# Layer 0 attention with key chunks taken two by two, softmax sums of two head pairs in one step, a bias moved to GpSimd, and the arms of the branch exchanged

### What is the reference?

```
# x (16, 512, 128); mod = silu(c) @ wmod, split into sa, ca, ga, sb, cb, gb
h = layernorm(x) * (1 + ca) + sa
sim  = einsum('bhid,bhjd->bhij', q, k) * 64 ** -0.5      # q, k, v = h @ Wq, Wk, Wv, 8 heads
out  = einsum('bhij,bhjd->bhid', softmax(sim), v)
x = x + ga * (out @ Wout + bout)
h = layernorm(x) * (1 + cb) + sb
best = argmax(softmax(h @ w_gate)); gate = its probability
# a token keeps its gate only if it is among the first CAP=100 of its expert, over all batches in order
x = x + gb * gate * kept * (h @ w_expert + b_expert)
# layer 1: the same frame, attention with relative bias, then
# out = sum_e cw_e * (silu(x @ w_gate_e) * (x @ w_up_e)) @ w_down_e
```

### What was edited?

In layer 0 the step list of a pair becomes: scores of chunks 0 and 1; value products 2 and 3 of the pair before; two maxima; scores 2 and 3; two maxima; value products 0 and 1; transposed maxima; projection. Side steps hang on spots "a" to "e". The sums of two pairs are held side by side in `PS` and multiplied with ones in four products of 32 output columns each, one `z0` for two pairs, and the reciprocal, its spread and its transposes likewise go once for two pairs. The expert bias of layer 0, until now a product of one row with ones on TensorE, is multiplied by its gate and added on GpSimd. Layer norm scratch exists twice. The last expert of the first own batch goes into `O` instead of `Y`. The short list is now the arm of `If`, the long one that of `Else`. The split weights `ws` lie over `w0` to make room.

```diff
     def after0(k, at):
 
-        chosen = [("gate0",)] if k >= first else [("count",)]
-        between = {(1, 0): [("out0",), ("ln", 1)], (1, 1): [("lnb", 1)], (1, 2): [("ht", 1)], (1, 3): chosen,
-                   (2, 0): [("pos",)] if k >= first else [], (2, 1): [("full",)] if k == EARLY - 1 else []}
+        between = {(1, 0): [("out0",), ("ln", 1)], (1, 1): [("lnb", 1)], (1, 2): [("ht", 1)], (1, 3): [("gate0",)],
+                   (2, 0): [("pos",)]}
         for s in between.get(at, ()):
             add(k, *s)
 
-    def before0(k, at):
-
-        between = {(1, 1): [("load",)], (1, 3): [("ln", 0)], (2, 0): [("scb",)],
-                   (2, 1): [("lnb", 0)], (2, 2): [("ht", 0)], (2, 3): [("gates",), ("xp",)]}
-        for s in between.get(at, ()):
+    def before1(k, at):
+
+        for s in {(2, 0): [("ln", 2)], (2, 1): [("lnb", 2)], (2, 2): [("ht", 2)]}.get(at, ()):
             add(k, *s)
 
-    def before1(k, at):
-
-        for s in {(2, 0): [("ln", 2)], (2, 1): [("lnb", 2)], (2, 2): [("ht", 2)]}.get(at, ()):
+    def between0(k, at):
+
+        if k == first:
+            table = {(0, "e"): [("out0",), ("ln", 1)], (1, "b"): [("lnb", 1)], (1, "c"): [("ht", 1)],
+                     (1, "e"): [("gate0",)], (2, "b"): [("pos",), ("ln", 2)], (2, "c"): [("lnb", 2)],
+                     (2, "d"): [("ht", 2)]}
+        else:
+            table = {(0, "e"): [("out0",), ("ln", 1)], (1, "c"): [("lnb", 1)], (1, "e"): [("ht", 1)],
+                     (2, "a"): [("count",)], (3, "a"): [("full",)] if k == EARLY - 1 else []}
+        for s in table.get(at, ()):
+            add(k, *s)
+
+    def opening0(k, at):
+
+        for s in {(0, "a"): [("load",)], (1, "d"): [("ln", 0)], (2, "a"): [("scb",), ("lnb", 0)],
+                  (2, "c"): [("ht", 0)], (3, "a"): [("gates",), ("xp",)]}.get(at, ()):
             add(k, *s)
...
             maxima, turned = ahead(k, p)
             prev = (k, p - 1) if p else (k - 1, PAIRS - 1)
-            for jc in range(NC):
-                add(k, "sc0", p, jc)
-                if jc:
-                    add(k, "sum0", p, jc)
-                elif prev[0] >= 0:
-                    add(prev[0], "pv0", prev[1], NC - 1)
-                if p == jc == 0 and k:
-                    add(k, "v0", 0)
-                    add(k, "v0", 1)
-                if jc:
-                    add(k, "pv0", p, jc - 1)
-                if k == 0 and (p, jc) in ((1, 0), (2, 0)):
-                    add(0, "init", 2 + p)
-                if jc == 1 and prev[0] >= 0:
-                    add(prev[0], "z0", prev[1])
-                if jc == 1 and 0 < PAIRS * k + p <= E1:
-                    add(k, "expert", PAIRS * k + p - 1)
-                if jc in (1, 2):
-                    n = len(maxima) // 2
-                    steps.extend(maxima[n * (jc - 1):n * jc])
-                if jc == 3:
-                    steps.append(turned)
-                    if prev[0] >= 0:
-                        add(prev[0], "zt", prev[1])
-                    project(k, p)
+            n = len(maxima) // 4
+
+            def beside(spot):
                 if k:
-                    after0(k - 1, (p, jc))
+                    between0(k - 1, (p, spot))
                 if k < last:
-                    before0(k + 1, (p, jc))
-                else:
-                    before1(first, (p, jc))
+                    opening0(k + 1, (p, spot))
+
+            add(k, "sc0", p, 0)
+            add(k, "sc0", p, 1)
+            add(k, "sum0", p, 1)
+            beside("a")
             if prev[0] >= 0:
-                add(prev[0], "rz0", prev[1])
+                if p % 2 == 0:
+                    add(prev[0], "z0", prev[1] // 2)
+                add(prev[0], "pv0", prev[1], 2)
+                add(prev[0], "pv0", prev[1], 3)
+                if p % 2 == 0:
+                    add(prev[0], "zt", prev[1] // 2)
+            if k == 0 and p in (1, 2):
+                add(0, "init", 2 + p)
+            if 0 < PAIRS * k + p <= E1:
+                add(k, "expert", PAIRS * k + p - 1)
+            steps.extend(maxima[:2 * n])
+            beside("b")
+            add(k, "sc0", p, 2)
+            add(k, "sc0", p, 3)
+            add(k, "sum0", p, 2)
+            add(k, "sum0", p, 3)
+            if prev[0] >= 0 and p % 2 == 0:
+                add(prev[0], "rzb", prev[1] // 2)
+            steps.extend(maxima[2 * n:])
+            beside("c")
+            if prev[0] >= 0 and p % 2 == 0:
+                add(prev[0], "rz0", prev[1] // 2)
+            if p == 0 and k:
+                add(k, "v0", 0)
+                add(k, "v0", 1)
+            add(k, "pv0", p, 0)
+            add(k, "pv0", p, 1)
+            steps.append(turned)
+            beside("d")
+            project(k, p)
+            beside("e")
...
             def sum0(ph, p, jc):
 
                 t = ph.k
                 pool.wait_ge(p0_up.sem, p0_up.at(ph.path, t, NC * p + jc))
+                ps = PS[:, p % 2, :, :]
                 if jc == 1:
-                    pool.wait_ge(z0_ps.sem, z0_ps.at(ph.path, t, p - 1))
-                    pool.tensor_tensor(PS[:, :, :], Pt[:, 0, :, :], Pt[:, 1, :, :], ALU.add
-                                       ).then_inc(ps0_up.sem, 1)
+                    pool.wait_ge(z0_ps.sem, z0_ps.at(ph.path, t, p // 2 - 1))
+                    pool.tensor_tensor(ps, Pt[:, 0, :, :], Pt[:, 1, :, :], ALU.add).then_inc(ps0_up.sem, 1)
                 else:
                     pool.wait_ge(ps0_up.sem, ps0_up.at(ph.path, t, 3 * p + jc - 2))
-                    pool.tensor_tensor(PS[:, :, :], PS[:, :, :], Pt[:, jc, :, :], ALU.add
-                                       ).then_inc(ps0_up.sem, 1)
+                    pool.tensor_tensor(ps, ps, Pt[:, jc, :, :], ALU.add).then_inc(ps0_up.sem, 1)
+
+            def gate0(ph):
+
+                if ph.first:
+                    pool.wait_ge(s_small, 160)
+                pool.tensor_tensor(gbe, gates[:, ph.par, 1, :], be[:, :], ALU.mult).then_inc(pool_a.sem, pool_a.add())
+                pool.wait_ge(pool_a.sem, pool_a.n)
+                pool.wait_ge(y0_up.sem, y0_up.at(ph.path, ph.k))
+                pool.tensor_tensor(nrm[:, :, :], nrm[:, :, :], gbe.unsqueeze(1).broadcast_to([P, NC, D]), ALU.add
+                                   ).then_inc(yb_up.sem, 1)
...
-            def z0(ph, p):
-                act.wait_ge(z0_ps.sem, z0_ps.at(ph.path, ph.k, p))
-                act.wait_ge(o0_up.sem, o0_up.at(ph.path, ph.k, p - 1))
-                act.activation(rz0, unit(ph, "z0", p)[:, 0, :], COPY).then_inc(zc_up.sem, 1)
-
-            def zt_step(ph, p):
-
-                act.wait_ge(rz_up.sem, rz_up.at(ph.path, ph.k, p))
-                act.activation(rzb.rearrange("p (b c) -> p b c", c=QR),
-                               rzs[:, :].unsqueeze(2).broadcast_to([P, S // QR, QR]), COPY).then_inc(rzb_up.sem, 1)
+            def z0(ph, m):
+                act.wait_ge(z0_ps.sem, z0_ps.at(ph.path, ph.k, m))
+                act.wait_ge(rz_up.sem, rz_up.at(ph.path, ph.k, m - 1))
+                act.activation(zrow[:, :], unit(ph, "z0", m)[:, 0, :], COPY).then_inc(zc_up.sem, 1)
+
+            def rzb_step(ph, m):
+
+                act.wait_ge(rz_up.sem, rz_up.at(ph.path, ph.k, m))
+                act.wait_ge(rzt_up.sem, rzt_up.at(ph.path, ph.k, m - 1))
+                act.activation(rzb[:, :, :].rearrange("p a (b c) -> p (a b) c", c=QR),
+                               rzs[:, :, :].rearrange("p a b -> p (a b)").unsqueeze(2)
+                               .broadcast_to([P, 2 * S // QR, QR]), COPY).then_inc(rzb_up.sem, 1)
...
-            def zt_step(ph, p):
-
-
-                t = ph.k
-                dve.wait_ge(zc_up.sem, zc_up.at(ph.path, t, p))
-                dve.transpose(zt, rz0).then_inc(A.sem, A.add())
-                dve.wait_ge(A.sem, A.n)
-                dve.wait_ge(rzb_up.sem, rzb_up.at(ph.path, t, p - 1))
-                dve.reciprocal(rzs[:, :], zt[:, ::QR]).then_inc(rz_up.sem, 1)
-
-            def rz0_step(ph, p):
-
-                t, o = ph.k, pairs_out[(PAIRS * ph.k + p) % len(pairs_out)]
-                dve.wait_ge(rzb_up.sem, rzb_up.at(ph.path, t, p))
-                dve.transpose(rz0, rzb).then_inc(A.sem, A.add())
-                dve.wait_ge(A.sem, A.n)
-                dve.wait_ge(oc0_up.sem, oc0_up.at(ph.path, t, p))
-                dve.tensor_tensor(o, o, rz0, ALU.mult).then_inc(o0_up.sem, 1)
+            def zt_step(ph, m):
+
+
+                t = ph.k
+                dve.wait_ge(zc_up.sem, zc_up.at(ph.path, t, m))
+                dve.transpose(zt, zrow[:, :]).then_inc(A.sem, A.add())
+                dve.wait_ge(A.sem, A.n)
+                dve.wait_ge(rzb_up.sem, rzb_up.at(ph.path, t, m - 1))
+                dve.reciprocal(rzs[:, :, :], zt[:, ::QR].unsqueeze(1).broadcast_to([P, 2, S // QR])
+                               ).then_inc(A.sem, A.add())
+                dve.wait_ge(A.sem, A.n)
+                for a in range(2):
```

(113 more changed lines are left out.)

19 lines of the change are left out of this document (9 added, 10 removed).

### What did one profiled run look like?

How to read it: one execution, slowest core, us unless ns; L and a number is a source line. 1 busy time by engine, 2 the same in 40 slices (tenths; PEclk the granted TensorE clock), 3 DMA queues, 4 the chain that set the end, 5 groups by cost and what they waited for, 6 DMA issues and landing times.

```text
span 603.5 us, 8748 instructions; the slowest of 8 cores (596.7 to 603.5 us)
## 1 busy us (share of the span) xinstructions
PE 564.6 (94%) x3180; PEld 355.0 (59%) x3180; DVE 374.9 (62%) x683; ACT 337.1 (56%) x508; POOL 265.9 (44%) x220
## 2 busy tenths in 40 slices
PE   6899999999999799999989899999999988899996
PEld 6544455555545455444546445457667676788885
DVE  4557846784678356867673865894734366645455
ACT  4356655666575445546543456767466565546652
POOL 3156743674366245364201012405333444556663
PEclk8799999999999899899987799999999998989999
DMA  7209530000000000000000000000000000000000
GB/s 181 63 2 264 173 89 1 1 18 0 2 2 1 5 1 2 0 1 2 0 2 1 1 1 0 2 1 1 1 1 1 2 0 1 9 10 2 1 0 18
DMA packets 11027, 12.98 MB, mean 22 GB/s; under 512 B 1345, under 2 KB 8802, under 8 KB 10978
## 3 DMA queue, kind: packets, MB, share of 16 engines
q1 hardware_dynamic: 10978, 12.34, 7.3%
HBM read 11.79 MB, written 0.55 MB: 20 GB/s over the span
## 4 chain that ended last, share of the span: by engine, by line
PE 64%; DVE 17%; issue 8%; ACT 6%; POOL 2%; DMA 1%; SPq 0%; POOLq 0%; ACTq 0%; DVEq 0%
PE ring L1310 39%; PE O L1310 12%; PE Y L1310 9%; DVE nm L1183 3%; DVE nm L1056 3%; PE Y L1406 2%; ACT nrm L827 2%; DVE st L1028 1%; DMA Pt<-wqkv 1%; POOL rstd L731 1%; ACT th L949 1%; DVE acc L1280 1%; DVE th L1258 1%; DVE qk L1050 1%; PE ring L1581 1%
## 5 line engine op out<-in xcount | busy, mean ns | idle before, releaser
L787 POOL TENSOR_TENSOR hs<-hs,th 128x512 f32<-128x512 f32 x64 | 93.3, 1458 | 103.0 <-DVE th L1258 102.9
L1310 PE MATMUL O<-Pt,V 128*64 128x512 f32 (+1 forms) x512 | 105.9, 629 | 0.0
L855 ACT ACTIVATE Pt<-ring 128x1024 f32<-128x1024 f32 x64 | 65.4, 1023 | 61.5 <-PE ring L1310 60.1
L1258 DVE SCALAR_TENSOR_TENSOR th<-th,ring 128x512 f32<-128x512 f32 x64 | 44.0, 687 | 83.4 <-ACT th L949 83.3
L1056 DVE TENSOR_REDUCE nm<-ring 128x2 f32<-128x1024 f32 x64 | 75.3, 1220 | 31.3 <-PE ring L1310 31.1
L1310 PE MATMUL ring<-qk 64*128 64x512 f32 x512 | 83.8, 436 | 6.4 <-DVE qk L1050 3.2
L918 ACT ACTIVATE Pt<-ring 128x1024 f32<-128x1024 f32 x64 | 65.1, 1024 | 43.5 <-PE ring L1310 43.3
L1183 DVE TENSOR_REDUCE nm<-ring 128x2 f32<-128x1024 f32 x64 | 76.0, 1220 | 20.8 <-PE ring L1310 20.6
L745 POOL TENSOR_TENSOR PS<-PS,Pt 128x1024 f32<-128x1024 f32 x32 | 76.3, 2385 | 16.3 <-ACT Pt L855 15.3
L1310 PEld LDWEIGHTS ring<-qk 64*128 64x128 f32 x512 | 44.3, 189 | 54.0 <-issue 29.7
L946 ACT ACTIVATE hs<-ring 128x512 f32<-128x512 f32 x64 | 38.2, 597 | 67.2 <-PE ring L1310 67.2
(11 more groups left out here) (194 smaller groups left out, 793.1 us busy)
## 6 DMA issues: line engine op xcount, KB each, us to landing
wgu<-wgu SPq DMA_DIRECT2D x8, 512.0 KB, 9.7
wd<-wd SPq DMA_DIRECT2D x8, 256.0 KB, 10.1
biasd<-tabx SPq DMA_DIRECT2D x1, 2048.0 KB, 10.8
xin<-x SPq DMA_DIRECT2D x4, 256.0 KB, 2.7
Pt<-wqkv SPq DMA_DIRECT2D x1, 768.0 KB, 7.3
Pt<-wmod SPq DMA_DIRECT2D x2, 256.0 KB, 5.0
out<-acc SPq DMA_DIRECT2D x4, 128.0 KB, 1.8
wgate<-wmod SPq DMA_DIRECT2D x2, 128.0 KB, 7.2
```

What stands on the lines that cost most here:

```text
L787: pool.tensor_tensor(hs[:, turn(ph, n), :], hs[:, turn(ph, n), :], th[:, n % 2, :], ALU.mult).then_inc(hs_up.sem, 1)
L855: act.activation(Pt[:, jc, :, :], unit(ph, "sc0", p, jc)[:, :, :], EXP, scale=SCALE0).then_inc(p0_up.sem, 1)
L1258: dve.scalar_tensor_tensor(th[:, n % 2, :], th[:, n % 2, :], 1.0, unit(ph, "gu", n)[:, 0, :], ALU.add, ALU.mult).then_inc(gs_up.sem, 1)
L1310: return pe.matmul(o, lhsT, rhs, start=start, stop=stop, **k)
```

### What were the times without the change?

| | value |
|---|---|
| time before, median of 3 runs | 603.55 us (602.13 to 604.08) |
| the profiled execution's own time | 605.24 us |
| span of the profiled (slowest) core | 603.5 us |
| spans of the 8 cores | 596.7 to 603.5 us |
| busy TensorE (PE) / VectorE (DVE) / ScalarE (ACT) / GpSimd (POOL) | 94% / 62% / 56% / 44% |
| batch in full flow of layer 0, 135 to 195 us: PE / DVE / ACT / POOL busy | 58.84 / 40.28 / 36.67 / 31.81 us of 60 |
| share of the chain of waits that ended last: PE / DVE / issue / ACT / POOL | 64% / 17% / 8% / 6% / 2% |

### Faster or slower?

Slower: a run takes 0.89% more time than it did.

| | before | after |
|---|---|---|
| median, all runs of both (6 each) | 604.6 us | 609.34 us |
| ratio after / before | | 1.0089, 95% interval 1.006 to 1.0117 |
| span of the profiled core | 603.5 us | 609.0 us |
| the profiled execution's own time | 605.24 us | 611.03 us |
| busy PE / DVE / ACT / POOL | 94 / 62 / 56 / 44% | 89 / 63 / 54 / 44% |

A forecast was written before the change was run, and what follows sets the result against it. The prediction took TensorE to bound layer 0. Savings of 7.7 us (sums), 3.3 us (bias) and 3 us (second normalization) made 14 us, less 2 us for new waits: 591.5 us, range 582 to 601 us.

The forecast's parts named there:

- What leaves TensorE's queue counts almost in full: Layer 0, batch in full flow: TensorE busy 58.84 of 60 us, next engine 40.28, so work removed there saves almost its length.
- new waits of the grouped order: Layer 0: 2 us taken off the 14 us gain, as two score products in a row want two free ring tensors.
- The sums, 7.7 us: Layer 0 products with ones: four narrow ones side by side serve two pairs in one's time, saving 2 x 0.96 us a batch.
- lose work: DVE and ScalarE shed half of the sum copies and first transposes, but are off the path; no gain counted.
- The bias, 3.3 us: Layer 0 expert bias: its 0.41 us TensorE product, four times in each own batch, moves to GpSimd, saving 3.3 us.
- The second normalization, 3 us: Layer 0: ScalarE waits there, delaying an exponential and stalling TensorE about 1 us; later placement, with fewer product changes, saves 3 us.
- The branch and the last expert in O: Exchanged arms of the branch and last expert's output in O: worth under 1 us by themselves.
- The way to the other side: Layer 0: narrow products don't overlap, TensorE waits 0.6 us more in each of 16 pairs: 607 us; slower by over 0.3%: 0.12.

### Why was the prediction wrong?

The prediction was 591.5 us (582 to 601) and faster; measured were 609.34 us and 0.9% slower.

The main cause of the outcome: the new order of the steps, with the sums of two pairs at once, makes the engines wait for one another. TensorE's idle time from the first exponential of layer 0 into layer 1 rose from 9.5 to 33.0 us. With both undone and the rest of the change kept, that idle time was 7.8 us, the kernel took 598.99 us where the kernel before took 610.87 on that chip (0.981), and up to the ninth exponential of layer 1 it needed 290.7 us where the changed one needed 307.7, 17 us more. Either alone beside the rest also lost: the paired sums in the old order gave 1.031 of the kernel before, and the new order with sums by pair and a mended entry to layer 1 gave 1.009, though there two gaps of 3.0 and 2.2 us are a collision of its own in the shared tensor `Y`. How the 17 us divide between the two stays open. By stretches (medians of the cores, which do not add up exactly; the start is 0.5 us shorter) 10.9 us lie in the four batches of layer 0 (251.5 for 240.6 us) and 7.1 at the entry to layer 1 (26.9 for 19.8). That last part was shown alone: with ScalarE's spread of the reciprocals and VectorE's last scaling each put one key chunk later there, nothing else changed, the kernel took 602.13 us, 7.2 us less. The net loss is small only because the other parts gained some 12 us (598.99 for 610.87; 587.3 for 601.0 by the median span of cores 0 to 3).

Point by point:

- "What leaves TensorE's queue counts almost in full." It is busy 19.6 us less over the span, and the kernel is slower. The rule holds only while nothing else comes to hold the queue. TensorE was bound so tightly because each step of VectorE and ScalarE had its place between two products; a new order had to be priced by the waits it makes, not only by the products it drops.
- The step that failed: "I take off 2 us for new waits of the grouped order, since two score products in a row want two free ring tensors." It was 23.5 us more of idle time. The kind of wait was right for a part: TensorE stood 12.8 us over the four batches of layer 0 in front of a ring tensor that VectorE hadn't reduced yet, 2.0 us before the change. But two score products in a row are not all that held them: with sums by pair in the same order it was 7.1 us. VectorE works in the order of the list: it stood 1.42 us waiting for the copied sums, with scores for the maxima ready behind them, and TensorE then waited 0.96 us. Two value products in a row (1.9 us) don't cover two reductions (2.4 us): 0.45 us in every other pair. The norms ahead of layer 1 were left half a pair: gaps of 3.16 and 3.66 us, the second behind a VectorE scaling that took 2.83 us for 0.69 while GpSimd added. At the entry to layer 1 ScalarE waited 2.58 us for VectorE and TensorE 2.91 us for ScalarE, and a spell of low clock followed.
- The sums, 7.7 us. The product was sized rightly: 0.99 us for two pairs, where one took 0.96. But I said that DVE and ScalarE "lose work" and are off the path. ScalarE's busy time fell from 337.1 to 329.9 us, but VectorE's rose from 374.9 to 381.5 us, with four small copies at each step, and the latency grew. With the old order and paired sums, it was 8.8 us from the first transpose to two scaled pairs, the output product waited 1.88 us, and the kernel took 623.82 us; with the sums' VectorE step two reductions later in the grouped order, 638.01 us.
- The bias, 3.3 us, from the product of one row that GpSimd now adds. The mechanism was right, the size too small: the gate's products took 3.61 us (238.59 to 242.20) and now 1.07 (239.65 to 240.72), so 2.5 us in each own batch and 5.1 in all. Without the one-row products between them the others cost 0.27 us each, not 0.41. The sum also left out the clock. In the kernel before it fell to its lower level at these products on every core, in both own batches, for 3.4 to 10.2 us; in no kernel without the one-row products did it fall there. With the old order and sums by pair the fourth batch had 0 to 3.4 us of low clock on a core, where it was 5.8 to 11.7 before, and took 69.2 us for 73.1, more than the 2.5 us of products; what of it is the clock was not tried apart.
- The second normalization, 3 us, for a stall of TensorE of about a microsecond behind a late exponential. There was nothing to win. The exponential did start late, but TensorE had other products queued: its idle time in the second batch was 0.5 us in all, and the prediction's own 58.84 us busy of 60 left 1.2. A late ScalarE was read as a stall of TensorE without looking at TensorE's own idle time.
- "The branch and the last expert in O are worth under 1 us by themselves." The branch was worth far more: with the arms, and the last wait for the stores, put back the kernel took 614.93 us, 5.6 more; 5.0 of them in the batch of the branch, 1.9 in the next, less 1.8 at the end of the program. The gap of 2.8 us and the low clock behind it stood in the trace of the kernel before, near 204 us, but its timeline put the gap down to a VectorE step, the residue of a projection. It wasn't that: with the arms exchanged and the order as before, the same products began 1.2 us or more ahead of that step, without a gap.
- The last expert in `O` took away more than the prediction saw. It wasn't tried alone, but the kernel before stood 1.87 us for the tensor `Y` there on every core, and on six of the eight 3.4 us of low clock followed; with the change both are gone. The expert stage of the second own batch took 74.0 us, where it was 76.3, and 74.65 on the two cores without the low clock.
- The way to the other side (607 us) was that the narrow products don't overlap and that TensorE waits 0.6 us more in each pair. The first part is false; the second was the right kind of loss and too small: 4.7 us more idle time in the second batch is 1.2 us a pair.

### What carries over to other kernels?

Where engines walk one common list in order, the busy share of the leading engine doesn't say what a reordering brings: follow each moved step through every engine, and ask what stands behind it in that engine's queue while it waits for its input. Halving the number of small steps by doubling their size made a longer chain here, and its place must be chosen anew. When a large change disappoints, look for single crossed waits: here two steps moved by one chunk were worth 7 us, and undoing the headline parts while keeping the side parts was the better kernel.

### What did the runs show of the hardware?

- Small VectorE copies can wait for GpSimd. A copy of 32 x 16 elements from SBUF to SBUF took 0.17 us when GpSimd was free; when an addition of GpSimd was running it took until that ended: 0.73 us in the changed kernel (149.47 to 150.20, addition from 147.81 to 150.17) and 2.29 us in the one with the sums later (165.29 to 167.58, addition from 165.21 to 167.56). That is why four of them took 0.70 us at the entry to layer 1 and 3.93 with the sums later. A scaling of 128 x 512 elements with both inputs in SBUF did the same (2.83 us for 0.69), while the transpose of 128 x 512 elements beside the first of these additions took its usual 0.71 us. The Trainium skill, page "SBUF — State Buffer", section "SBUF: two separate sides", says that GpSimd shares a port pair with VectorE instructions in a 2-port perf mode or with two SBUF inputs, under an exclusive lock, and that the loser fully blocks; the traces agree.
- A taken branch to code behind the other arm cost time. With the long arm in between TensorE stood for 4.0 us at the branch (2.6 to 3.2 us in the kernel before); with the taken arm next, nothing is seen there. The end of the program took 1.8 us more then (from the last VectorE instruction 2.3 us became 4.0), but the last wait for the stores had moved out of the arm as well, so that the branch does this isn't shown. The Trainium skill, page "Runtime: NRT & Kernel Launch", section "Instruction fetch mechanics", says that a taken branch out of the fetched window makes the engine wait for its code; the traces agree with that, but show no fetch itself.
- Gaps cost more than their length. Behind the pause at the branch TensorE had its lower clock for 3.4 us on six cores of the kernel before, and in the changed kernel, from the first of the two gaps near 260 us on, for 6.8 to 10.2 us on every core. With the entry to layer 1 mended the low clock there was gone as well: 4.6 us less of gaps were worth 7.1 us.
- Products of one row with ones, alternating with full ones, brought the lower clock as well, though TensorE hardly stood idle (gaps of at most 0.12 us in the 5 us ahead of them): it fell on all eight cores both times they came, and at this step never in the seven kernels without them.
